# Two attention stages of a fused kernel: the split of five PSUM banks between scores and turned weights, 3 + 2 before, 4 + 1 after

## What was changed

The number of PSUM banks used stays at five. Scores rotate over banks 0, 1, 2 and 4 instead of 0, 1 and 2; turned weights use bank 3 alone instead of 3 and 4. The scores of unit v now wait for the exponential of unit v - 4 (v - 3 before), and the transposes of unit u for the copy of unit u - 1 (u - 2 before). The feed-forward part takes over banks 0 to 3 near the end of the flow, and its waits follow the new places.

```diff
-    SCORES = (0, 1, 2)
-    TURNED = (3, 4)
+    SCORES = (0, 1, 2, 4)
+    TURNED = (3,)
...
                         else:
-                            pe.wait_ge(fl.s_exp, fl.total - (2 if c == F_PRE else 0))
+                            pe.wait_ge(fl.s_exp, fl.total - (2 if c == F_PRE else 3))
                     if p == KT and c < F_FILL:
                         if c == F_PRE:
                             pe.wait_ge(fl.s_exp, fl.total - 1)
                         else:
-                            fl.turned_out(pe, fl.total - 2)
+                            fl.turned_out(pe, fl.total - 1)
```

## What the kernel has to compute

```python
scores = einsum('bhqd,bhkd->bhqk', q, k) / sqrt(HD)
scores = where(causal, scores, finfo.min)
probs = softmax(scores, axis=-1)
o = einsum('bhqk,bhkd->bhqd', probs, v)
```

## Where the time went without the edit

| | before |
|---|---|
| time, median of 3 runs | 2533.99 us (2533.1 to 2535.69) |
| the profiled execution: time, span | 2538.1 us, 2536.1 us |
| granted TensorE clock, mean | 0.978 |
| PE busy | 2406.8 us (95%) |
| DVE busy | 1754.9 us (69%) |
| ACT busy | 1212.6 us (48%) |
| POOL busy | 843.4 us (33%) |

### Its profile

One profiled execution on the slowest core, in us unless ns is written; L12 is line 12 of the kernel. 1 busy time (PEld: TensorE's weight loads), 2 busy tenths in 40 slices (PEclk: granted clock), 3 DMA queues, 4 the chain that ended last, 5 costly groups with the idle time before them and its releaser, 6 DMA issues.

```text
span 2536.1 us, 43160 instructions
## 1 busy us (share of the span) xinstructions
PE 2406.8 (95%) x13984; PEld 1629.8 (64%) x13984; DVE 1754.9 (69%) x4221; ACT 1212.6 (48%) x3463; POOL 843.4 (33%) x1251
## 2 busy tenths in 40 slices
PE   5889999999999999987899999999999999999996
PEld 3556666666666666654666666566666666788885
DVE  5677888887787778879377877868787877312222
ACT  2355444544444544445356657675666656211111
POOL 2333344444444434432144444443333434000000
PEclk9899999999999999998999999999999998999998
DMA  9234221222232212222222122322212242701101
GB/s 346 95 109 110 101 75 68 93 76 101 84 109 84 101 63 73 80 92 79 100 97 101 51 81 93 117 68 80 101 41 91 70 172 81 278 34 71 38 17 38
DMA packets 101613, 238.34 MB, mean 94 GB/s; under 512 B 19688, under 2 KB 23784, under 8 KB 96784
## 3 DMA queue, kind: packets, MB, share of 16 engines
q1 hardware_dynamic: 101392, 235.60, 26.2%
HBM read 155.28 MB, written 80.30 MB: 93 GB/s over the span
## 4 chain that ended last, share of the span: by engine, by line
PE 71%; DVE 17%; issue 5%; DMA 3%; ACT 2%; POOL 1%; SPq 0%; DVEq 0%; ACTq 0%; POOLq 0%
PE bank L1655 32%; PE bank L233 13%; PE bank L249 8%; PE bank L272 8%; PE bank L665 5%; DVE lay_lut_w L648 4%; PE bank L237 3%; DVE lay_nmax L287 3%; DVE lay_pt L319 2%; DMA h_work<-lay_hh 2%; DVE lay_eq L631 1%; ACT lay_w L334 1%; PE bank L477 1%; PE bank L1704 1%; DVE lay_x L385 1%
## 5 line engine op out<-in xcount | busy, mean ns | idle before, releaser
L347 POOL TENSOR_SCALAR lay_w<-lay_w,lay_rs 128x128 f32<-128x128 f32 (+3 forms) x1024 | 680.9, 674 | 1235.5 <-DVE lay_rs L300 1235.2
L334 ACT ACTIVATE lay_w<-bank,lay_nmax 128x128 f32<-128x128 f32 (+3 forms) x1024 | 542.7, 530 | 802.2 <-DVE lay_nmax L287 782.4
L287 DVE TENSOR_REDUCE lay_nmax<-bank 128x1 f32<-128x128 f32 (+3 forms) x1024 | 493.2, 483 | 296.4 <-PE bank L237 292.5
L249 PE MATMUL bank<-all_ident,lay_w 128*128 128x128 f32 x2560 | 458.9, 279 | 24.1 <-DVE lay_pt L319 11.3
L648 DVE SCALAR_TENSOR_TENSOR lay_lut_w<-lay_eq,lay_lut,lay_lut_w 128x528 f32<-128x528 bf16 x480 | 406.7, 847 | 1.7
L249 PEld LDWEIGHTS bank<-all_ident,lay_w 128*128 128x128 f32 x2560 | 305.3, 143 | 76.5 <-issue 35.0
L317 ACT ACTIVATE lay_pt<-bank 128x128 f32<-128x128 f32 (+3 forms) x768 | 320.9, 418 | 64.9 <-PE bank L249 64.7
L233 PE MATMUL bank<-lay_kt,lay_qt 64*128 64x128 f32 (+3 forms) x1024 | 261.1, 491 | 22.9 <-ACT lay_w L334 21.8
L233 PE MATMUL bank<-lay_m_kt,lay_m_qt 32*128 32x256 f32 (+3 forms) x1024 | 252.0, 483 | 11.1 <-ACT lay_w L334 10.2
L1655 PE MATMUL bank<-lay_f_h,lay_f_w 128*128 128x512 f32 (+1 forms) x1056 | 256.0, 395 | 0.0
L1655 PEld LDWEIGHTS bank<-lay_f_h,lay_f_w 128*128 128x128 f32 (+1 forms) x1056 | 196.0, 187 | 43.6 <-issue 0.6
(11 more groups left out here) (157 smaller groups left out, 2998.0 us busy)
## 6 DMA issues: line engine op xcount, KB each, us to landing
h_work<-lay_hh SPq DMA_DIRECT2D x60, 512.0 KB, 3.0
lay_h<-h_work SPq DMA_DIRECT2D x15, 2048.0 KB, 8.0
x_work<-lay_x SPq DMA_DIRECT2D x24, 1024.0 KB, 4.7
lay_x<-x_work SPq DMA_DIRECT2D x24, 1024.0 KB, 5.9
w_work<-lay_lut_w SPq DMA_DIRECT2D x32, 528.0 KB, 3.1
lay_f_w<-w_work SPq DMA_DIRECT2D x11, 1536.0 KB, 11.8
lay_m_h<-h_work SPq DMA_DIRECT2D x8, 2048.0 KB, 8.0
lay_lut_w<-in_idx_dram SPq DMA_DIRECT2D x32, 264.0 KB, 2.8
```

Source lines behind the costliest of these rows:

```text
L249: mm = pe.transpose(self.bank[self.TURNED[u % len(self.TURNED)]][:, to * P:(to + 1) * P], self.w[:, u % self.WR, m * P:(m + 1) * P], self. ...
L287: dve.tensor_reduce(self.nmax[:, u % self.SMALL:u % self.SMALL + 1], self.scores(u)[:, 0:n * P], AX, ALU.max, negate=True).then_inc(self.s ...
L334: act.activation(self.w[:, u % self.WR, 0:n * P], self.scores(u)[:, 0:n * P], ACT.Exp, bias=self.nmax[:, k:k + 1], accum_out=self.sums[:, ...
L347: pool.tensor_scalar(w, w, self.rs[:, k:k + 1], 1.0, ALU.mult, ALU.mult).then_inc(self.s_norm, 1)
```

## Forecast, written ahead of the run

PE was taken to bound the flow nearly everywhere, DVE some steps ending each GQA iteration. 48 us plus 10 us less some 16 us gave about +42 us: 2576 us, with 8 chances in 10 for 2532 to 2630 us.

## Measured

The edit cost 9.4% of the run time.

| | before | changed |
|---|---|---|
| time, median | 2534.84 us (4 runs) | 2772.63 us (4 runs, 2764.31 to 2783.82) |
| ratio, 95% interval | | 1.0937 (1.0918 to 1.0956) |
| span of the profiled execution | 2536.1 us | 2766.3 us |
| granted TensorE clock, mean | 0.978 | 0.962 |

The kernel became 9.4% slower, 237.8 us. The direction was forecast, the size was not: 2772.6 us is far above the range. Each engine runs the same work in the same order in both kernels.

A forecast was written before the change was run, and what follows sets the result against it.

The forecast's parts named there:

- a transpose would wait for the copy just before it: Transposes on PE: before, PE could be two copies ahead and waited 21.7 us; each wait gets longer and new ones appear.
- the copy comes late behind maximum and exponential: ACT copies behind the same step's exponential, which needs DVE's maximum; where DVE is behind, the whole string comes late.
- a wait of 3.2 us: Second transposes at the place read from the trace: with one bank they wait until 841.8, which is 3.2 us.
- 3 us for each of 16 GQA iterations: Loss at the end of each GQA iteration, where side work piles up on DVE: 48 us in all.
- the other waits: Other turns in the same stretch of a GQA iteration would wait one or two microseconds, partly absorbed.
- 10 us more in the stages of smaller heads: Loss added for the stages of smaller heads, beside the GQA iterations: 10 us.
- That is the most it can bring: Gain from the fourth score bank: most of the 32.0 us that scores waited for exponentials goes, at most.
- some 16 us recovered: Score waits truly recovered, taken off the loss: some 16 us; part of the 32.0 us only becomes a later wait.

## Afterwards

### Why the prediction was wrong

The cause of the measured outcome, 237.8 us or 9.4% more, is the single bank for turned weights, and the fourth score bank gives next to nothing back. With one turned bank and the old three score banks the kernel took 2784.6 us, with four score banks 2772.6 us, with two turned and three score banks 2534.8 us. PE's waits at the transposes went from 22.3 us to 266.8 us in all.

The way in which one bank costs so much was tested. A step of the program handles one unit, 128 queries of one head. PE may transpose a unit only when the unit just before it is copied out, and in ACT's and DVE's program that copy stands behind the exponential and the maximum of a later unit, which it does not need. With the copy put ahead of them in every step the changed kernel took 2614.6 us: 158 of the 238 us came back by order alone, and the waits at the transposes fell from 266.8 to 155.3 us. The order is no gain of its own as far as it was tried: put in for every second step of the kernel with two turned banks, it cost 24 us (2558.5 us). In every step it was not tried with two banks. DVE's lookup work is not what makes the difference between one bank and two: with most of it taken out, one bank still took 228.6 us more than two (2654.6 against 2426.0). How the remaining 80 us divide between the copies' own length, the waits for normalised weights (22.3 us in that run) and what the new order itself costs stays open.

Point by point:

- That PE bounds the kernel, that a transpose would wait for the copy just before it, and that the copy comes late behind maximum and exponential: right. At the place worked out from the trace, near the end of a GQA iteration, a wait of 3.2 us was forecast for the second transposes, and they waited 2.98 us on average.
- "3 us for each of 16 GQA iterations", 48 us: this is the step that failed. It took one such place per iteration and called the other waits partly absorbed. In the changed kernel the waits at the transposes of the GQA stage were 173 us (141 in odd steps, 32 in even ones), over 10 us for each iteration. The largest are at four places where the program gives PE only 0.24 or 0.41 us of work between two transposes: 0.9 + 2.4 + 0.7 + 3.0 = 6.9 us in each iteration. PE, the engine that bounds the kernel, had no slack to absorb them: the stage grew by 141.4 us.
- "10 us more in the stages of smaller heads": the same term sized far too small, and it had no working. The waits there were 94 us (42 in even steps, 52 in odd ones), and the stages grew by 82.4 us. The trace of before had shown only 1.4 us of waits for copies there; that number told nothing of what one bank less would cost.
- "That is the most it can bring", of the 32.0 us of score waits, with some 16 us recovered: the 32.0 us went altogether, and with them a further 82 us that had counted as busy time of the score groups (513.1 to 430.7 us). But they went with three score banks as well (1.4 us and 435.6 us), since PE was now held at the transposes instead. A wait that only changes its place is no gain; the bank itself was worth some 12 us.
- Not in the sum: waits also stretch PE's busy time. The time covered by transposes alone rose by 80 us, as a transpose behind a wait overlaps no matmul before it.
- Not in the sum either: the lower clock. Time at 1.2 GHz went from about 112 to about 210 us, and the GQA value groups' busy time rose from 168.5 to 185.1 us. An estimate from the changed kernel's own four executions: from the one at a mean clock of 0.963 to the one at 0.954 the time rose by 19.5 us, so the fall from 0.978 to 0.962 is worth some 35 us. No run isolated it.

The Trainium skill's page "Perfetto Trace Analysis", section "Matmuls", says that independent groups should rotate through different PSUM banks so that the copying out of one overlaps the matmuls of the next. The trace agrees: with one bank for the transposes the copy of a unit cannot overlap the next unit's transposes, and PE stood 217.7 us for copies, 21.7 us with two.

### What to carry to other kernels

A ring of one buffer makes producer and consumer take turns, so its cost is not read from the waits that a ring of two shows (21.7 us here, and 217.7 us after). It is read place by place: the producer's other work between two fills, against the time until the consumer's copy is done, which includes all that stands ahead of the copy in the consumer's program. Go through every pair of fills in a period, not only the worst one. Before giving a buffer to another ring, ask whether that ring's waits would stay once the first one is tight; and where a buffer must be scarce, try the instruction that frees it ahead of work that it does not depend on. Measure that, as it delays the work behind it: with one bank it brought 158 us, with two banks, in every second step, it cost 24 us.

### What the runs showed of the hardware

Some waits of two to three microseconds on PE were followed by the lower clock. In the changed kernel, at the same place of sixteen GQA iterations, PE waited 2.4 to 3.4 us; the eight value matmuls behind took 3.1 to 3.25 us in four of them (granted clock 0.50 to 0.54), 2.2 us in two, and 1.72 to 1.73 us at a clock of 1.00 in ten. Waits of the same 2.95 us stand on both sides, so the length of the wait alone did not decide it. From kernel to kernel the mean clock was lower where PE waited more at the transposes: 0.978 with 22.3 us of such waits, 0.973 with 155.3 us (copies first in every step), 0.967 with 213.5 us (in even steps), 0.962 with 266.8 us. It is no exact law: with one turned and three score banks it was 0.953 with 264.5 us, and the changed kernel itself ran at 0.954 to 0.963. Its four executions took 2764.3 us at 0.963, 2768.2 us at 0.962, 2777.1 us at 0.956 and 2783.8 us at 0.954.

The Trainium skill's page "TensorE: Matmul & The Clock Gate", section "A second HAM failure mode: psum-queue depth-cycling", reports a kernel whose clock went up and down because PE idled for short times between groups while it cycled through PSUM banks. The runs here agree in this: more waits between groups went with more time at the lower level, 210 us against 112 us.

Busy time of matmuls can hold standing time. The same 2048 score matmuls made groups of 513.1 us in the kernel before and 430.7 us in the changed one, though the mean record of one matmul did not shrink (491 and 483 ns before, 508 and 487 ns after). "Perfetto Trace Analysis" in the Trainium skill, section "Identifying the Most-Contended Engine", warns that TensorE's matmul busy share is no good measure of how near it is to its peak; here 82 us of it went together with the score waits.
